# Edge sums over windows of 128 destination nodes instead of 64 in a graph layer with experts

**Profiler page.** The page is one execution under the profiler, slowest core; times in us unless marked ns, Lnnn a source line. Parts: engine busy times, 40 slices in busy tenths (PEclk is TensorE's granted clock), DMA queues, the critical chain, the costliest instruction groups (busy, mean ns, idle before and its releaser), DMA issues.

```text
span 2435.4 us, 50046 instructions
## 1 busy us (share of the span) xinstructions
PE 2315.0 (95%) x14191; PEld 2099.9 (86%) x14191; DVE 1194.1 (49%) x5645; ACT 569.3 (23%) x2088; POOL 1585.9 (65%) x1671
## 2 busy tenths in 40 slices
PE   0299999999999999999999999999999999999998
PEld 0289999898989989989898998999989989898996
DVE  7534554454454545445454454544545445444542
ACT  6402222221222212122222221212212222121222
POOL 0577777777676667666666666676766766666710
PEclk9998988787788888787888887878888888778887
DMA  9543444444343334434343343343433433333310
GB/s 366 195 118 112 125 124 124 118 123 119 109 118 107 109 109 116 115 109 116 106 116 112 107 116 110 114 117 105 120 106 110 116 109 115 112 109 110 115 46 14
DMA packets 126853, 287.22 MB, mean 118 GB/s; under 512 B 31813, under 2 KB 69573, under 8 KB 126698
## 3 DMA queue, kind: packets, MB, share of 16 engines
q0 software_dynamic: 79728, 217.82, 31.4%
q1 hardware_dynamic: 45082, 56.23, 7.1%
q10 hardware_dynamic: 2016, 12.85, 1.3%
HBM read 261.07 MB, written 25.69 MB: 118 GB/s over the span
## 4 chain that ended last, share of the span: by engine, by line
PE 94%; ACT 2%; DVE 1%; issue 1%; DMA 1%; ACTq 0%; DVEq 0%
PE p_agg L396 35%; PE p_C L524 10%; PE p_A L661 8%; PE p_A L459 6%; PE p_E L565 6%; PE p_B L518 6%; PE p_E L564 5%; PE p_A L658 4%; PE p_F L442 4%; PE p_A L656 3%; PE p_E L559 2%; PE p_B L514 2%; ACT agg L341 2%; PE p_B L515 2%; PE p_D L423 1%
## 5 line engine op out<-in xcount | busy, mean ns | idle before, releaser
L275 POOL DMA_INDIRECT rows<-xn,idx x1661 | 1583.7, 953 | 742.9 <-issue 468.4
L396 PEld LDWEIGHTS p_agg<-sel,rows 128*128 128x128 f32 x6644 | 914.0, 221 | 23.6 <-DVE sel L388 6.5
L396 PE MATMUL p_agg<-sel,rows 128*128 128x64 f32 x6644 | 908.1, 302 | 9.1 <-DVE sel L388 5.6
L388 DVE TENSOR_SCALAR sel<-iota_f,relc,wc 128x64 f32<-128x64 f32 x1661 | 404.8, 332 | 33.7 <-issue 18.5
L472 DVE TENSOR_TENSOR agg<-p_A,xt 128x256 f32 (+1 forms) x98 | 41.6, 424 | 670.9 <-PE p_A L459 670.9
L524 PE MATMUL p_C<-xn2T,wpk 128*128 128x128 f32 x1568 | 257.8, 335 | 0.0
L524 PEld LDWEIGHTS p_C<-xn2T,wpk 128*128 128x128 f32 x1568 | 249.7, 250 | 0.0
L661 PE MATMUL p_A<-wpk,h2T 128*128 128x256 f32 x392 | 202.0, 670 | 0.0
L661 PEld LDWEIGHTS p_A<-wpk,h2T 128*128 128x128 f32 x392 | 114.3, 321 | 72.6 <-issue 55.2
L565 PE MATMUL p_E<-rpk,onerow 1*128 1x64 f32 x784 | 170.0, 296 | 0.0
L459 PE MATMUL p_A<-wpk,a1T 128*128 128x256 f32 x392 | 169.2, 581 | 0.0
(11 more groups left out here) (106 smaller groups left out, 2186.9 us busy)
## 6 DMA issues: line engine op xcount, KB each, us to landing
rows<-xn,idx POOLq DMA_INDIRECT x1661
agg<-in_x SPq DMA_DIRECT2D x14, 896.0 KB, 7.8
xn<-agg ACTq DMA_DIRECT2D x14, 896.0 KB, 8.3
xnt<-xn SPq DMA_DIRECT2D x98, 128.0 KB
xt<-in_x SPq DMA_DIRECT2D x98, 128.0 KB
out<-y SPq DMA_DIRECT2D x98, 128.0 KB
wpk<-in_packed SPq DMA_DIRECT2D x1, 2057.0 KB
src_i<-in_src SPq DMA_DIRECT2D x1, 833.0 KB, 11.5
```

The costliest lines, as they stand in the source:

```text
L275: nc.gpsimd.indirect_dma_start(rows[:, st.par, k, :], None, xn, bass.IndirectOffsetOnAxis(idx[:, st.par, k:k + 1], 0)).then_inc(rows_lande ...
L388: last = nc.vector.tensor_scalar(sel[:, g, k - K0[g], :], iota_f[:], relc[:, k:k + 1], wc[:, k:k + 1], ALU.is_equal, ALU.mult)
L396: last = nc.tensor.matmul(bank_[:, c * WIN:(c + 1) * WIN], rows[:, st.par, K0[g] + k, c * P:(c + 1) * P], sel[:, g, k, :], start=(k == 0), ...
```

**Old kernel.**

| what | value |
|---|---|
| time, median of 3 (range) | 2437.63 us (2432.29 to 2444.19) |
| span of the profiled execution | 2435.4 us |
| PE matmul, busy | 2315.0 us (95%), 14191 instructions |
| PE weight load, busy | 2099.9 us (86%) |
| VectorE, busy | 1194.1 us (49%) |
| ScalarE, busy | 569.3 us (23%) |
| GpSimd, busy | 1585.9 us (65%) |
| chain that ended last | PE 94%, of which the edge matmuls (L396) 35% |
| gathers | 1661, 953 ns each on GpSimd |
| DMA | 287.22 MB, mean 118 GB/s |

**Task.**

```python
x = x + gnn(layernorm(x), src, dst, edge_weight, eps, w1, b1, w2, b2)
x = x + ffn(layernorm(x))

def gnn(x, edge_src, edge_dst, edge_weight, ...):    # x [12500, 256], 212500 edges sorted by dst
    msgs = edge_weight[:, None] * x[edge_src]
    agg = jax.ops.segment_sum(msgs, edge_dst, num_segments=N)
    h = (1.0 + eps[0]) * x + agg
    return jax.nn.relu(h @ w1 + b1) @ w2 + b2

def ffn(x, ...):        # shared MLP 256-256-128-256 plus 4 experts 256-128-64-256, the best 2 weighted
    return shared + gated
```

**Modification.** The constant WIN goes from 64 to 128. A selection is then 128 edges x 128 nodes, each edge matmul streams 128 columns and writes 128 columns of PSUM, the add to the aggregate covers 2 x 128 columns instead of 2 x 64, and the aggregate has 64 more columns of padding. The groups, their edges, the gathers and the node work are as before; the test of the flag allows spans under 128.

```diff
 P = 128
 D = 256
 KD = D // P
-WIN = 64
+WIN = 128
 GROUPS = 3
```

**Outcome.** Run time went down by 7.8%.

With windows of 128 nodes the kernel takes 2253.04 us (median of 4, 2252.68 to 2255.77), against 2440.91 us for the kernel before in the same comparison: ratio 0.9221, 95% interval 0.9183 to 0.9259, or 188 us less.

What follows compares the result with a forecast made beforehand. The prediction took TensorE to bound the kernel, so only matmul pitch and clock counted: 2438 + 30 (pitch) - 185 (clock) = 2283 us. It predicted 2285 us, range 2180 to 2425.

Steps and rivals of the forecast that it cites:

- TensorE bounds the kernel: Steady stretch before the change: TensorE busy 2029.81 of 2030 us at clock 0.81, so only matmul pitch and clock count.
- The weight load sets the pitch, and 128 columns hide under it: Edge matmuls: doubling columns to 128 adds about 6 ns each, 40 us over 6,644 instructions, of which 30 us was taken.
- The low stretches end earlier: Edge runs streaming twice the columns make low-clock stretches shorter and rarer: about two thirds of 276 us, 185 us gained.
- Gathers are unchanged: GpSimd's gathers stay as they were and add no term to the forecast sum.
- VectorE off the path: VectorE's selections double in width; even if their 405 us doubled, it stays under three quarters busy and costs nothing.
- The way to slower: Clock stays at 0.81, wider selections delay a few edge groups: 40 us of pitch plus waits give 2480 us; slower 0.13.

**Why the prediction was right, and where a term was off.**

**Main cause.** The kernel became 188 us faster (2440.91 to 2253.04 us) because the edge matmuls stream more columns behind each weight load, and TensorE's granted clock then comes back sooner: 0.91 instead of 0.81 in the steady stretch. With only the stream widened to 128 columns, and VectorE's work left at 64, the kernel took 2255.88 us at clock 0.90; with only VectorE's work widened it took 2447.73 us at 0.80, against 2449.7 us for the kernel before in that comparison. The wider stream also writes wider into PSUM, and no run separates the two.

**"TensorE bounds the kernel."** Right for the kernel before: busy 2029.81 of 2030 us. It is also the reason why a busy share alone can't tell how fast the kernel could be; the clock under it was 0.81.

**"The weight load sets the pitch, and 128 columns hide under it"; 30 us.** Right, and the size was too large. The pitch is the time from one start to the next. At full clock 24 instructions with 64 columns took 2.62 us before (1053.32 to 1055.94), 109 ns each; with 128 columns 2.68 us (1029.11 to 1031.79), 112 ns each. That is 2.5 ns x 6644 = 17 us for twice the columns. That the load sets the pitch is inferred from this; no run changed the load. The prediction divided the length of a run by its instructions, and such a length holds the tail of the last one. The Trainium skill, page "TensorE: Matmul & The Clock Gate", section "LDWEIGHTS (loading the stationary operand)", has a load take its columns / 1.2 ns whatever the rows, by which an estimate for 128 columns is 107 ns. The 109 ns at full clock agrees; at the low clock the same pitch is 5.01 us / 24 = 209 ns (1026.64 to 1031.65), so there the measurement goes another way: the pitch slows with the clock.

**"The low stretches end earlier"; 185 us.** Right in kind, mis-sized. An estimate from the clock takes as lost the share by which the mean granted clock is short of 1.0: before, 0.19 x 23.32 = 4.4 us a tile; after, 0.09 x 21.35 = 1.9 us. The difference of 2.5 us over 98 tiles is about 245 us, give or take some 20, as the clock has two digits. A check on it that needs no clock: the changed kernel with 14 gathers a tile instead of 17 runs a tile in 20.96 us, which is 2.36 us under the 23.32 before, 231 us net of the pitch, or 248 us with it put back. The prediction took every second tile as slow, at a cost of 5.63 us each, and two thirds of the sum as the gain. In the trace 36 of 87 tiles were slow before (their edge run of 24 went at half clock from end to end), 41%, which at that cost is 0.41 x 98 x 5.63 = 226 us, and none was slow after: all of it came, and not two thirds. The rest of the 245 us fits the falls having become rarer in the other tiles as well: in 23 of 90 tiles after, the last layer with 256 columns ran at full clock, against 1 of 87 before.

Where the clock falls, when it does, did not change: around the layers with 256 columns, behind the one-row and 64-column matmuls. There the kernel after shows 0.72 (1024 to 1030 us). What changed most is the recovery. In the slow tiles before, the run of 24 edge matmuls behind these layers took 5.22 us, wholly at half clock, and the next 128-column layers went at half clock too; after, it took at most 4.18 us and the layers behind it went at full speed. With that one run alone widened (24 of 68 instructions a tile) the kernel took 2259.54 us at 0.90. The Trainium skill, page "TensorE: Matmul & The Clock Gate", section "What's actually happening", says that the throttled level is the default and activity releases it. The traces agree as far as the low level ended inside a run of wider matmuls (4.04 us); it lasted through the run of 64 columns (5.22 us), though TensorE had no gap there. The Trainium skill, page "TensorE: Matmul & The Clock Gate", section "HAM oscillation — how this bites in real kernels", puts the falls down to waits of the engine. Here the measurement goes another way: in the kernel before, TensorE was busy for all 6.00 us from 1018 to 1024, in which the clock fell (0.87), and for the 12 us at 0.50 behind them, so in this kernel a fall needs no gap that the trace shows.

**"Gathers are unchanged", nothing in the sum.** This is the step that failed: the number of gathers is unchanged, but the sum had TensorE alone set the time, and GpSimd, which issues them, became the limit. A gather starts every 1.25 us (0.95 us busy, 0.30 us of issue), so 17 of them take 21.3 us. Against 23.32 us a tile that was slack; TensorE's new 20.96 us lies under it. The changed kernel takes 21.35 us a tile, its chain is GpSimd and issue for 55%, and TensorE stood idle for 32 of 1930 us. With 14 gathers a tile instead of 17 it took 2210.7 us, 42 us less (45 us by the ratios to the kernel before); the same edit took 14 us off the kernel before, for a cause that stays open. So the gathers ate between 28 and 45 us of what the clock had given, and 0.39 us x 98 = 38 us by the steady stretches.

**VectorE off the path.** Right: its busy time rose from 1194.1 to 1272.4 us, and with its wider work alone the time stayed the same (ratio 1.0003).

**The sum.** Forecast -185 + 30 = -155 us; measured about -245 by the clock, +17 by the pitch, +38 by the gathers, together -190. The gain by the clock was put too low by 60 us, the pitch too high by 13 us, and the 38 us of the gathers were missing. That the forecast of 2283 us came within 30 us is in part luck: the missing term hid more than half of what the first one was short of.

**The way to slower**, that the clock answers to something other than the streamed columns and stays at 0.81, did not come: with the wider stream alone it was 0.90.

**What to carry to other kernels.**

When TensorE is busy all the time but its granted clock is under 1, look at what it streams behind each weight load: where twice the columns hardly change the pitch (109 and 112 ns here), they are almost free in time and may bring the clock back. Here it was enough to widen the run that follows the stretch in which the clock falls. Before counting on the gain, work out the next floor as the start-to-start time of every other engine times its instructions, not as its busy share; here a GpSimd at 65% was 2 us a tile from being the limit. And to see which half of a change works, pad with zeros: it changes one cost at a time.

**What the runs showed of the hardware that was not expected.**

- The clock fell to half while TensorE had no gap in the trace, and in 36 of 87 tiles 24 matmul instructions with 64 columns behind loads of 128 x 128, 5.22 us back to back, did not bring it back. With 96 or 128 columns it was back by the expert run behind them in every tile of the steady stretch, and the mean was the same with 96 as with 128 (0.91 both). Between 64 and 96 nothing was tried.
- Columns of zeros count as much as real ones here: 0.90 with zeros in the upper half, 0.91 with the real selections.
- VectorE's selection of 128 x 128 took 362 ns against 332 ns for 128 x 64: twice the columns for 9% more time.
